# The product of scan states and C in a selective scan, moved from DVE to POOL

### What does this kernel compute?

```python
dA = jnp.exp(delta[..., None] * A)
dBu = delta[..., None] * Bm[:, :, None, :] * u[..., None]

def step(h, inp):
    dA_t, dBu_t, C_t = inp
    h = dA_t * h + dBu_t
    return (h, jnp.einsum('bdn,bn->bd', h, C_t))
...
_, ys = jax.lax.scan(step, h0, (dA.transpose(1, 0, 2, 3), dBu.transpose(1, 0, 2, 3), Cm.transpose(1, 0, 2)))
y = ys.transpose(1, 0, 2) + u * D_param
```

### What was edited?

The product of hst and Cb is issued by POOL and no longer by DVE. DVE's scan of unit k now waits until product k-2 has read its hst buffer. POOL's product waits for the scan, for the saved rows of C, for its own product before it, and for PE's use of the hC buffer two units back. POOL's later memsets (lines 447 to 453 of the kernel before) follow the last product.

```diff
@@ gpsimd
+            def weigh_states(k):
+
+                g = k // CC
+                gp.wait_ge(bc_saved, 2 * NG * (g + 1))
+                gp.wait_ge(scan_done, k + 1)
+                if k >= 2:
+                    gp.wait_ge(h_used, k - 1)
+                if k >= 1:
+                    gp.wait_ge(hC_ready, k)
+                nc.gpsimd.tensor_tensor(hC[k % 2], hst[k % 2], Cb[:, NG * g:NG * (g + 1), :].rearrange("p n t -> p (n t)"), MULT).then_inc(hC_ready, 1)
+
+            gp.wait_ge(dA_zeroed, 2)
+            for k in range(NUNIT):
+                weigh_states(k)
+            gp.wait_ge(hC_ready, NUNIT)
             gp.wait_ge(yb_ready, CC)
@@ vector
             for k in range(NUNIT):
-                g = k // CC
                 dve.wait_ge(dA_ready, k + 1)
                 dve.wait_ge(dBu_ready, k + 1)
+                if k >= 2:
+                    dve.wait_ge(hC_ready, k - 1)
                 V.tensor_tensor_scan(hst[k % 2], dA[k % 2], dBu[k % 2], 0.0, MULT, ADD).then_inc(scan_done, 1)
                 if k + 1 < NUNIT:
                     weigh_input(k + 1)
-                dve.wait_ge(scan_done, k + 1)
-                if k >= 2:
-                    dve.wait_ge(h_used, k - 1)
-                V.tensor_tensor(hC[k % 2], hst[k % 2], Cb[:, NG * g:NG * (g + 1), :].rearrange("p n t -> p (n t)"), MULT).then_inc(hC_ready, 1)
```

### What did one profiled run look like?

The page is one execution under the profiler, slowest core; times in us unless marked ns, Lnnn a source line. Parts: engine busy times, 40 slices in busy tenths (PEclk is TensorE's granted clock), DMA queues, the critical chain, the costliest instruction groups (busy, mean ns, idle before and its releaser), DMA issues.

```text
span 533.0 us, 7571 instructions
## 1 busy us (share of the span) xinstructions
PE 360.7 (68%) x2818; PEld 266.2 (50%) x2818; DVE 221.7 (42%) x539; ACT 117.3 (22%) x264; POOL 79.6 (15%) x123
## 2 busy tenths in 40 slices
PE   6878992186676566666558968776945059999950
PEld 5646771163444233222234545444745059999940
DVE  2355568973111010000128578999975101111103
ACT  1023340022111110001100377558011002211200
POOL 4004324500000000007002000000050510000024
PEclk9979997587999887687877989998975559999985
DMA  8999600004999999999940000000000769999613
GB/s 340 431 423 432 235 2 1 0 0 152 407 426 430 425 432 427 427 433 428 390 106 7 26 1 0 1 0 2 0 0 1 229 174 280 272 278 281 188 37 85
DMA packets 23990, 109.35 MB, mean 205 GB/s; under 512 B 3804, under 2 KB 15196, under 8 KB 19740
## 3 DMA queue, kind: packets, MB, share of 16 engines
q1 hardware_dynamic: 22508, 106.96, 53.7%
q0 software_dynamic: 896, 1.77, 1.1%
q10 hardware_dynamic: 560, 0.28, 0.2%
HBM read 103.29 MB, written 5.26 MB: 204 GB/s over the span
## 4 chain that ended last, share of the span: by engine, by line
PE 46%; DVE 18%; DMA 17%; issue 6%; ACT 6%; POOL 4%; SPq 2%; POOLq 0%; DVEq 0%; ACTq 0%
PE ps L1349 8%; DMA ring<-in_w2q_dram 7%; DMA ring<-in_w1q_dram 7%; PE ps L1361 6%; DVE ring L897 5%; PE ps L1207 4%; PE ps L1193 4%; PE ps L1060 3%; PE ps L1231 2%; DVE ring L890 2%; PE ps L1082 2%; SPq L283 2%; POOL slots_in L465 2%; PE ps L1101 1%; DVE ar L677 1%
## 5 line engine op out<-in xcount | busy, mean ns | idle before, releaser
L1207 PE MATMUL ps<-ring,ar 128*32 128x192 f32 x768 | 45.4, 399 | 25.4 <-ACT ar L542 15.1
L1193 PE MATMUL ps<-ring,ar 128*32 128x384 f32 x384 | 42.1, 579 | 18.6 <-DMA ring<-in_w1q_dram 16.5
L1207 PEld LDWEIGHTS ps<-ring,ar 128*32 128x32 f32 x768 | 31.9, 131 | 35.5 <-DMA ring<-in_w2q_dram 16.5
L1349 PE MATMUL ps<-ring 128*128 128x128 f32 x384 | 47.6, 283 | 0.0
L1349 PEld LDWEIGHTS ps<-ring 128*128 128x128 f32 x384 | 46.2, 199 | 0.2 <-issue 0.2
L828 DVE TENSOR_TENSOR ar<-ps,b 128x384 f32<-128x384 f32 x16 | 8.9, 558 | 70.0 <-PE ps L1197 70.0
L1293 PE MATMUL ps<-ring,cst 128*128 128x288 f32 x96 | 27.7, 436 | 12.9 <-DVE ring L903 12.9
L1361 PE MATMUL ps<-ring 128*128 128x192 f32 x192 | 33.7, 326 | 0.0
L1193 PEld LDWEIGHTS ps<-ring,ar 128*32 128x32 f32 x384 | 14.3, 124 | 38.4 <-issue 38.2
L1013 DVE COPY ring<-ps 128x192 f32<-128x192 f32 x16 | 5.7, 358 | 63.7 <-PE ps L1361 63.7
L897 DVE TENSOR_TENSOR_SCAN ring<-ring 128x1152 f32<-128x1152 f32 x12 | 30.6, 2550 | 2.4 <-ACT ring L605 2.4
(11 more groups left out here) (220 smaller groups left out, 608.4 us busy)
## 6 DMA issues: line engine op xcount, KB each, us to landing
ring<-in_w1q_dram SPq DMA_DIRECT2D x16, 2304.0 KB, 30.4
ring<-in_w2q_dram SPq DMA_DIRECT2D x16, 2304.0 KB, 34.2
ring<-in_f_dram SPq DMA_DIRECT2D x32, 576.0 KB, 7.5
ring<-in_patches_dram SPq DMA_DIRECT2D x3, 576.0 KB, 5.8
slots_in<-ones SPq DMA_DIRECT2D x1, 1536.0 KB, 38.7
ring<-slots_in SPq DMA_DIRECT2D x16, 96.0 KB, 5.8
slots_out<-ring SPq DMA_DIRECT2D x16, 96.0 KB, 6.5
ring<-in_scan_w_dram SPq DMA_DIRECT2D x1, 1358.5 KB, 22.7
```

The costliest lines, as they stand in the source:

```text
L1193: ins = mm(ps[s % 2][32 * j:32 * j + 32, 0:NFT * 128], XSq[s % 2][:, a, c, :], w1s[s][:, a, c, fh * NFT * 128:(fh + 1) * NFT * 128], start ...
L1207: ins = mm(ps[4 + s % 2][32 * q:32 * q + 32, 0:D], hg[:, t, g0:g0 + 2, :].rearrange("p g b -> p (g b)"), w2s[s][:, q, fh * NFT + t, :], st ...
L1349: ins = mm(ps[bank + 2 * (b % 2)][:, c * 128:(c + 1) * 128], f1s[b][:, k, f * 128:(f + 1) * 128], slT[b % 2][:, k, :], start=(k == 0), sto ...
```

### What were the times without the change?

| | before |
|---|---|
| median of 3 runs | 534.21 us (532.84 to 534.51) |
| span of the profiled execution | 533.0 us |
| PE busy | 360.7 us (68%) |
| DVE busy | 221.7 us (42%) |
| ACT busy | 117.3 us (22%) |
| POOL busy | 79.6 us (15%) |
| scans, line 897 | 12, 2550 ns each, from 322.5 to 381.8 us |
| products with C, line 903 | 12, 1350 ns each |
| one unit of the steady scan on PE, by the timeline | 8 weight loads of line 1293: 1.75 us; 6 matmuls of the spreads, line 1266: 1.90 us |
| one unit on ACT, by the timeline | 4 exponentials, line 605: 1.77 us |
| mean granted TensorE clock | 0.853 |

### What did the forecast say?

The prediction took DVE to bound the scan units, at 3.85 us each instead of 4.99, ending the last product 9.8 us earlier; less 1 us for stalls, 534.2 - 8.8 = 525.4 us, range 521.5 to 531.5 us.

### What happened to the run time?

The edit cost 2.7% of the run time.

The kernel became slower: 549.1 us median of 4 runs (547.97 to 550.57), beside 534.36 us (532.84 to 537.43) for the kernel before on the same chip. The ratio is 1.027, with a 95% interval of 1.0231 to 1.0309. The profiled execution has a span of 548.0 us (before: 533.0).

What follows compares the result with a forecast made beforehand.

Steps and rivals of the forecast that it cites:

- what is left is about 3.85 a unit: In the run of scan units, DVE's unit of 4.99 us was to lose the 1.35 us product, leaving about 3.85 us.
- The rival that I gave: In the scan units, POOL and DVE contend for SBUF: 6.8 us a unit if served in turn, 554 us; slower had 0.12.
- DVE set the pace before: In the kernel before, from 339.3 to 369.3 us, DVE was said to be busy all 30.00 us, POOL idle.
- The forecast start of scan 2 at 333.2 us: The first two units were to stay put, scan 1 waiting for ACT until 329.37; scan 2 would start near 333.2.
- the 2.4 to 3.0 us scaled from its shorter operations: POOL's product of 1152 elements, scaled from its adds and products of 384 and 432 elements; 2.9 us was the estimate.
- The loop through PE and ACT: Loop of three units through POOL's later product, PE and ACT: about 11.4 us, so 3.8 a unit, level with DVE.
- 1 us for stalls: Taken off the gain for stalls in the PE and ACT loop and at ACT's switch to Silu.
- the 8.8 us of the forecast: Whole kernel's forecast gain: last product 9.8 us earlier, less 1 us for stalls.
- The end of the scan: Scan 11 was to end at 370.4 and POOL's last product at 373.4, where DVE's last product had ended at 383.18.

### Why was the prediction wrong?

The forecast was 525.4 us (521.5 to 531.5) with 0.84 on faster; the kernel took 549.1 us beside 534.36 us for the kernel before.

**The main cause.** POOL's product of two SBUF tiles and DVE's instructions with two SBUF inputs (the scan, and the weighing of the input that precedes it) are served one after the other. In the changed kernel the scan grew from 2.55 to 4.80 us where it overlapped POOL's product, and the product from 2.61 to 3.59 us where it overlapped DVE's weighing of the input. With POOL's product replaced by two memsets that take the same 2.60 us (the weighing by C left out, all waits kept), scans were 2.56 us and the kernel took 525.81 us beside 533.68 us for the kernel before. So the product was moved to another engine but not off DVE's time: 1.35 us of DVE's became 2.24 us of waiting per unit, and the unit went from 4.99 to 6.14 us. A further 0.17 us comes from the scan now standing directly behind the weighing whose result it needs: DVE's next instruction starts 1.42 us after the start of the weighing (344.33 to 345.75), where it was 1.25 us (341.82 to 343.07) in the kernel before.

**What failed: "what is left is about 3.85 a unit".** I took 1.35 off DVE's unit and kept the scan and the weighing of the input as long as they were alone. That holds only beside a POOL that does not run this product: measured 3.90 us with POOL writing only, 6.14 with the product. The rival that I gave, scan and product served in turn at 6.8 us a unit and 554 us, is what happened, and it deserved far more than 0.12. Its size was too high because POOL's product alone took 2.61 us and not 2.9, and because the records of neighbouring instructions overlap a little: 1.33 + 2.55 + 2.61 is 6.49, and 6.14 was measured.

The trace of the kernel before had the sign, in the very adds of 384 elements from which I scaled POOL's product. DVE's products of 4 elements on each partition, with both inputs in SBUF, take 0.16 us, and 0.83 where such an add is running:

```profile
84.62 0.16 DVE L656 TENSOR_TENSOR rs<-rs 72x4 f32<-72x4 f32 x1
...
89.04 1.00 POOL L400 TENSOR_TENSOR hA<-hA,ar 72x384 f32<-72x384 f32 x1
89.22 0.83 DVE L656 TENSOR_TENSOR rs<-rs 72x4 f32<-72x4 f32 x1
```

The small product ends at 90.05, and the add at 90.04.

The Trainium skill, page "SBUF — State Buffer", section "Who interferes with whom", says that a DVE instruction with two SBUF inputs contends with a GpSimd instruction that reads SBUF and not with one that only writes it, that the ports that the two engines share are an exclusive lock, and that the order of issue decides who blocks. The traces agree: who started later was held for the overlap less 0.11 to 0.20 us (2.24 of 2.39 us for the scan in the changed kernel, 2.23 of 2.43 for POOL where the scan came first, 2.42 of 2.55 for DVE's own product with C where POOL worked on idle tiles). POOL's memsets held neither of these DVE instructions (2.56 and 1.33 us beside them).

**What was right.**
- DVE set the pace before. The forecast start of scan 2 at 333.2 us, right behind the two units that ACT delays, was met: it started at 333.47. That was luck in part: POOL's first product was stretched to 3.56 us by the weighing, which I had not counted, and was over 0.57 us before scan 1 began only because that scan waited for ACT.
- POOL's product alone, 2.61 us, lies inside the 2.4 to 3.0 us scaled from its shorter operations (994 ns for 384 elements, 906 ns for 432).
- The loop through PE and ACT was no longer than DVE's unit: with POOL writing only, scans followed each other at 3.90 us from the second to the tenth, and then came one wait of 1.37 us for ACT at the switch to Silu, where I had taken off 1 us for stalls. That kernel's 7.9 us gain is the 8.8 us of the forecast, nearly.

**What was left out.** The end of the scan is exposed. From the last scan to the last product it cost 3.59 us more (2.24 of a held scan, 1.25 of POOL's slower product, 0.1 of handing over), and PE ran the matmuls behind it at a granted clock of 0.78 instead of 1.00, 1.70 us more. I had only counted POOL's slower product there. Why the clock fell stays open: PE had waited 2.95 us, but with scan and product made to take turns it waited 3.23 us and kept 1.00.

**Rivals that fell.** That the same tile or its neighbour matters: a POOL product of idle tiles, added to the kernel before, stretched DVE's product with C from 1.35 to 3.77 us and the kernel to 558.46 us beside 533.68. That both run at reduced speed: with the scan forced to wait for the product, each scan took 2.56 us, the unit 6.42 instead of 6.14 us, and the kernel 549.72 us, the same within its interval; and with the scan started ahead of the product, the scan kept its 2.56 us and the product alone was stretched, to 4.84. That another order of starts would help: with the scan ahead of POOL's product, DVE's next instruction was held instead (3.71 and not 1.33 us). The kernel took 546.92 us (546.53 to 552.69), a range that overlaps the 547.97 to 550.57 of the changed kernel, and from the first scan to the first add behind the scan it was as long (81.17 and 81.22 us).

**What stays open.** A POOL operation that reads one tile was not tried beside DVE's scan, so that it is the reading that collides rests on the memsets being free. A DVE instruction with one tile in SBUF and one in PSUM did run beside POOL's last product, and neither was held (four of them in 2.09 us, 2.11 with POOL idle; the product 2.61, and 2.62 us where no DVE instruction ran beside it).

### What carries over to other kernels?

Before work is moved from DVE to POOL, look at what each side reads: if DVE's remaining instructions take two SBUF tiles and POOL's new one is a product of SBUF tiles, add POOL's time to DVE's and do not take the maximum. Here that gives 1.33 + 2.55 + 2.61 against 1.33 + 2.55 + 1.35 us, a loss before anything else is counted. The sign in a trace is a DVE instruction whose duration grows with no idle time ahead of it, so compare durations with those of the same line undisturbed, and do not go by busy shares. Look for it in the kernel before, wherever the two engines already overlap.

### What did the runs show of the hardware?

- The turn changes between two DVE instructions that follow each other without a pause: where the scan came first, POOL, waiting since 344.02 behind it, went ahead of DVE's next instruction, which was held for 2.38 us. So POOL's product did not have to wait for a gap in DVE's work, and where DVE had no idle time it cost DVE 2.24 to 2.42 us of its 2.61. Where DVE waited for ACT anyway it cost less: 1.44 us in one scan, and nothing from the first product of the changed kernel.
- By the records, the one that is held loses the overlap less 0.11 to 0.20 us. A unit is 6.14 us with overlap and 6.42 in turns: of the 0.28 us, about 0.15 are this and 0.13 the handing over from POOL's product (until 359.45) to the scan (359.58).
- Two memsets of POOL, 1.54 and 1.06 us, ran beside DVE's weighing and scan and changed neither by more than 0.01 us. That does not make a memset free for every DVE instruction. A TENSOR_SCALAR with one SBUF input, behind the scan in the kernel before, took 0.66 us (a like one, 0.17) and ended 0.03 us after the memset beside it:

```profile
391.65 1.37 POOL L451 MEMSET ring<- 32x1536 f32 x1
...
392.39 0.66 DVE L929 TENSOR_SCALAR rs<-mv 128x5 f32<-128x5 f32 x1
...
393.51 0.17 DVE L932 TENSOR_SCALAR rs<-rs 128x5 f32<-128x5 f32 x1
```

  In the other five traces the same instruction took 0.25 to 0.73 us, and each time it ended 0.03 or 0.04 us after that memset. No run varied this.
